# Grouped one-hot operations, edge keys in two parts and two early loads in a four-layer graph network kernel

### What is the reference?

```python
h = x + segment_sum(x[src], dst)                                  # layer 0
y0 = relu(h @ new_w.T + lin_b)          # new_w comes from a small GRU step on a memory vector
msg = where(edge_type_2 == 0, x[src] @ W_data.T + b_data, x[src] @ W_control.T + b_control)
y1 = relu(segment_sum(msg, dst) + x @ W_self.T + b_self)          # layer 1
edge_sim = l2norm(edge_attr, axis=1) @ l2norm(question)           # layer 2
for _ in range(2):
    x = 0.5 * x + 0.5 * segment_sum(x[src] * edge_sim[:, None], dst) / max(degree, 1)
msg = x[src] @ W_msg.T + b_msg + edge_embed[clip(edge_type_9, 0, 8)]
y3 = gru_cell(segment_sum(msg, dst), x)                           # layer 3
# after each layer: x = layernorm(x + y)
```

### What was edited?

Operations on DVE that have the same form are grouped into one instruction with one more dimension: the three comparisons of `hot_block`, its three products, and the seven products of `rhs` (three and four). The features come from one comparison of a table `ftab`, which ScalarE now fills, with a constant pattern; ScalarE copies the fields for each half of the block by itself. ScalarE takes two thirds of the row sums instead of half. The edge keys and fields are computed in two parts, the chunks 0 to 3 before the loop and the rest at its step 0; the loads of the second part and of the question are issued from ScalarE's queue. Two pieces of the second part's ring are loaded ahead of the last block's rows. The small GRU step moves back by one step, the zeroing of `countsT` to after the last block.

```diff
+PARTS = [((0, 1), (1, 3)), ((4, NC - 5), (NC - 1, 1))]
+EARLY = 2
 # sync queue
             for n, a in enumerate((dst, src, ty2, ty9)):
-                for c, k in ((0, 1), (1, NC - 2), (NC - 1, 1)):
+                for c, k in PARTS[0]:
...
-            sp.dma_start(q_bc[:, :], quest...).then_inc(S["ld_q"], 16)
...
+                if b == NB - 1:
+                    sp.wait_ge(S["dots_done"], 2 * NC)
+                    for k in range(2):
+                        sp.wait_ge(row_out[k], 48 * 3)
+                    for k in range(EARLY):
+                        load(0, 0, k)
                 if 0 <= b < NB:
                     sp.wait_ge(S["set_out"], 2 * SETS * (b + 1))
...
 # ScalarE
-            for o, i in small:
+            act.dma_start(q_bc[:, :], quest...).then_inc(S["ld_q"], 16)
+            for o, i in small[0:4]:
                 act.dma_start(o, i).then_inc(S["ld_w"], 16)
+            for n, a in enumerate((dst, src, ty2, ty9)):
+                for c, k in PARTS[1]:
+                    act.dma_start(ei[:, n, ...], edge_dram(a, c, k)).then_inc(S["ld_edges2"], 16)
+            for o, i in small[4:]:
+                act.dma_start(o, i).then_inc(S["ld_w"], 16)
...
-                    nc.scalar.copy(fb[:, b % 2, :, :, :], slots[:, 0:6, b % 2, :].unsqueeze(3).to_broadcast([128, 6, NS, 4]))
-                    nc.scalar.copy(t9s[:, b % 2, :], slots[:, T9, b % 2, :]).then_inc(S["slots_read"], 1)
+                    for h, batch in enumerate(batches(b)):
+                        nc.scalar.copy(fields(b, h), slots[:, 0:6, b % 2, batch.start:batch.stop].unsqueeze(3).to_broadcast([128, 6, len(batch), 4]))
+                    nc.scalar.copy(ftab[:, b % 2, :, 0], slots[:, CTL, b % 2, :])
+                    nc.scalar.copy(ftab[:, b % 2, :, 3:12], slots[:, T9, b % 2, :].unsqueeze(2).to_broadcast([128, NS, 9])).then_inc(S["slots_read"], 1)
...
-                    for j in range(JS[m] // 2):
+                    for j in range(JS[m] * 2 // 3):
 # DVE
+            def edge_part(k):      # edge_keys and edge_fields, on the columns of PARTS[k] alone
...
-                for f in range(7):
-                    last = v.tensor_tensor(quads(rhs[:, f, 0:w, :], 4), quads(one, 4),
-                                           fq[:, c % 2, f, 0:w, :].unsqueeze(2).to_broadcast([B, w, KEYS // 4, 4]), ALU.mult)
+                for lo, hi in ((0, ALL), (ALL, 7)) if w == JM else [(f, f + 1) for f in range(7)]:
+                    last = v.tensor_tensor(rhs[:, lo:hi, 0:w, :].rearrange("p f t (a b) -> p f t a b", b=4),
+                                           quads(one, 4).unsqueeze(1).to_broadcast([B, hi - lo, w, KEYS // 4, 4]),
+                                           fq[:, c % 2, lo:hi, 0:w, :].unsqueeze(3).to_broadcast([B, hi - lo, w, KEYS // 4, 4]), ALU.mult)
...
-                v.tensor_scalar(featc[:, u, :, 1], fb[:, u, CTL, :, 0], 0.0, None, ALU.is_gt)
-                v.tensor_scalar(featc[:, u, :, 0], fb[:, u, CTL, :, 0], 0.0, None, ALU.is_equal)
-                v.tensor_tensor(featc[:, u, :, 3:12], t9s[:, u, :]..., iota_bf[:, 0:9]..., ALU.is_equal).then_inc(S["feat_done"], 1)
+                v.tensor_tensor(featc[:, u, :, :]..., ftab[:, u, :, :]..., fpat[:, :, :]..., ALU.is_equal).then_inc(S["feat_done"], 1)
...
-                    v.tensor_tensor(hot[ALL], numbers, field(ALL), ALU.is_equal).then_inc(S["hot_all"], 1)
-                    v.tensor_tensor(hot[SRC], numbers, field(SRC), ALU.is_equal)
-                    v.tensor_tensor(hot[CTL], numbers, field(CTL), ALU.is_equal)
+                    v.tensor_tensor(hot[:, ALL:SRC + 1], numbers, field[:, ALL:SRC + 1], ALU.is_equal).then_inc(S["hot_all"], 1)
                     dve.wait_ge(S["hot_all"], turn + 1)
-                    for k in (HI, MID, LO):
-                        last = v.tensor_tensor(hot[k], hot[ALL], field(k), ALU.mult)
+                    last = v.tensor_tensor(hot[:, LO:HI + 1], hot[:, ALL].unsqueeze(1).to_broadcast([128, 3, nt, 32, 4]), field[:, LO:HI + 1], ALU.mult)
                     last.then_inc(S["hot_full"], 1)
...
+                if i == FIRST:     # the question's norm: waits for ld_q and for ScalarE's square root
+                    ...
                 if i == -2:
-                    edge_keys()
-                if i == -1:
-                    edge_fields()
+                    edge_part(0)
...
-                    v.tensor_reduce(dots[:, n % 2, w // 2:w], ...)
-                if i == -1:
+                    v.tensor_reduce(dots[:, n % 2, w * 2 // 3:w], ...)
+                if i == 0:
                     memory_gru()
+                    edge_part(1)
```

More of the change, by code:

```diff
@@ L141, in program @@
         LO, MID, HI, ALL, CTL, SRC, T9 = range(7)
-        ohk = [at(A_OHK + n * 5376, [6, NT, 128], BF16) for n in range(2)]
         ei = at(A_OHK, [4, T], I32, B)
@@ L147, in program @@
         countsT = sb("countsT", [128, N])
+        fb = countsT[:, 2048:2672].bitcast(BF16).rearrange("p (u n) -> p u n", u=2)
+        featc = countsT[:, 2672:2984].bitcast(BF16).rearrange("p (u s f) -> p u s f", u=2, f=F)
         wtr = countsT[:, 0:2048].rearrange("p (a n) -> p a n", a=2)
@@ L154, in program @@
         fq = sb("fq", [B, 2, 7, JM, 4], BF16)
-        fb = sb("fb", [128, 2, 6, NS, 4], BF16)
-        t9s = sb("t9s", [128, 2, NS], BF16)
-        featc = sb("featc", [128, 2, NS, F], BF16)
+        ftab = sb("ftab", [128, 2, NS, F], BF16)
+        fpat = sb("fpat", [128, NS, F], BF16)
         simv = sb("simv", [B, T])
@@ L190, in program @@
         frow = sb("frow", [B, F])
[L191 to L194, removed]
+        fkey, fdo, fso, fdb, fsbl, fdg, fsk, ft2, ft9, ftmp = (at(A_STS + n * T, [T], F32, B) for n in range(10))
+        kb, same, same_tri = (at(A_STS + 10 * T + n * B, [B], F32, B) for n in range(3))
+        ohoff = at(A_STS + 10 * T + 3 * B, [B], BF16, B)
+        rhs12 = at(A_STS + 10 * T + 4 * B, [NB, F], BF16, B)
         counts = sb("counts", [B, NB, FN])
@@ L221, in program @@
         mark = sb("mark", [1, 1])
+        mark2 = sb("mark2", [1, 1])
         bank_sets = [ctx.enter_context(nc.psum_tensor(f"banks{i}", [128, 3, 512], F32)) for i in range(2)]
@@ L233, in program @@
         nov_p = gx[0:1, 440:441]
-        names = """ld_edges ld_x ld_w ld_q iota_done consts keys_done fields_done attr_dead square_done prod_done dots_done
+        names = """ld_edges ld_edges2 ld_x ld_w ld_q iota_done consts keys_done fields_done attr_dead square_done prod_done dots_done
             norm_in norm_out recip_done sims_done fq_done oh_ready table_done ranked rhs_ready routed slots_read slots_out feat_done hot_all
@@ L239, in program @@
             tile_ready keyrow same_ready tile_sums idx_ready tile_done over_zero over_zero_b over_in over_used fbv
-            counts_psum counts_sb acc_free h_ready lin_ready lin_free xc_ready sq_ready sd_in sd_ready
+            counts_psum counts_sb counts_full acc_free h_ready lin_ready lin_free xc_ready sq_ready sd_in sd_ready
             x_ready split_ready t_ready t_free tr_ready tr_free msg_ready m_ready gates_ready rz_ready n_in n_ready
@@ L251, in attr_dram, with hots, fields, edge_dram @@
             return attr[B * AT[c]:B * AT[c + 1], :].rearrange("(p j) d -> p j d", p=B)
+        def hots(h, batch):
+            return at(A_OHK + 5376 * h, [6, len(batch), 128], BF16)
+        def fields(b, h):
+            first, second = (len(a) * 24 for a in batches(b))
+            return fb[:, b % 2, h * first:first + h * second].rearrange("p (k s f) -> p k s f", k=6, f=4)
+        def edge_dram(a, c, k):
+            return a[B * AT[c]:B * AT[c + k]].rearrange("(c p j) -> p c j", p=B, j=JS[c])
         def bucket_of(s):
@@ L270, in _, with load @@
             for n, a in enumerate((dst, src, ty2, ty9)):
-                for c, k in ((0, 1), (1, NC - 2), (NC - 1, 1)):
-                    sp.dma_start(ei[:, n, AT[c]:AT[c + k]].rearrange("p (c j) -> p c j", j=JS[c]),
-                                 a[B * AT[c]:B * AT[c + k]].rearrange("(c p j) -> p c j", p=B, j=JS[c])).then_inc(S["ld_edges"], 16)
-            sp.dma_start(q_bc[:, :], quest.partition_broadcast(B).rearrange("p a d -> p (a d)")).then_inc(S["ld_q"], 16)
+                for c, k in PARTS[0]:
+                    sp.dma_start(ei[:, n, AT[c]:AT[c + k]].rearrange("p (c j) -> p c j", j=JS[c]), edge_dram(a, c, k)).then_inc(S["ld_edges"], 16)
+            def load(n, g, k):
+                m, turn = PASSES[n][0], (n * G + g) * G + k
+                to = ring[:, turn % RING, 0:PIECE] if m == SIM else ring[:, turn % RING, 0:ROW // 2].bitcast(BF16)[:, 0:PIECE]
+                sp.dma_start(to.rearrange("p (b n) -> p b n", n=GW), dense_g[m][:, g * GB:(g + 1) * GB, k * GW:(k + 1) * GW])\
+                    .then_inc(piece_in[turn % RING], 16)
             for i in range(FIRST, LAST):
@@ L319, in _ @@
                             sp.wait_ge(S["piece_used"], turn - RING + 1)
```

(139 more changed lines are left out.)

5 lines of the change are left out of this document (removed).

### What did one profiled run look like?

How to read it: one execution, slowest core, us unless ns; L and a number is a source line. 1 busy time by engine, 2 the same in 40 slices (tenths; PEclk the granted TensorE clock), 3 DMA queues, 4 the chain that set the end, 5 groups by cost and what they waited for, 6 DMA issues and landing times.

```text
span 1532.9 us, 21977 instructions
## 1 busy us (share of the span) xinstructions
PE 1198.2 (78%) x8769; PEld 855.4 (56%) x8769; DVE 825.4 (54%) x1302; ACT 560.9 (37%) x2048; POOL 90.3 (6%) x163
## 2 busy tenths in 40 slices
PE   0257776776666565675999999999999999999994
PEld 0135554554444343453677666777766666666672
DVE  2899999999999999993232100121100022422233
ACT  1658686867777686561100100000000000003223
POOL 0111010101010211100000000000000000000000
PEclk9978787877878787887999999999999999999997
DMA  6355655556463533346556566546788888754430
GB/s 107 98 128 185 236 200 179 214 165 231 135 225 126 212 132 135 152 171 223 151 167 183 160 187 190 173 140 223 268 286 293 289 287 292 273 175 123 130 110 17
DMA packets 137011, 282.50 MB, mean 184 GB/s; under 512 B 18567, under 2 KB 89980, under 8 KB 130678
## 3 DMA queue, kind: packets, MB, share of 16 engines
q1 hardware_dynamic: 132674, 271.33, 52.7%
q10 hardware_dynamic: 4204, 9.32, 2.5%
HBM read 199.03 MB, written 81.60 MB: 183 GB/s over the span
## 4 chain that ended last, share of the span: by engine, by line
PE 51%; DVE 39%; ACT 3%; issue 3%; SPq 2%; DMA 1%; ACTq 0%; DVEq 0%
PE banks L678 44%; DVE arena L938 9%; DVE arena L897 6%; DVE arena L963 4%; DVE arena L935 3%; DVE arena L933 3%; DVE arena L934 3%; DVE arena L893 2%; SPq L272 2%; DVE arena L886 2%; DVE r_t L888 2%; ACT arena L491 1%; PE banks L691 1%; DVE arena L905 1%; DVE r_t L911 1%
## 5 line engine op out<-in xcount | busy, mean ns | idle before, releaser
L678 PE MATMUL banks<-arena 125*128 125x375 bf16 (+3 forms) x3500 | 548.8, 316 | 33.8 <-ACT arena L491 18.3
L678 PEld LDWEIGHTS banks<-arena 125*128 125x128 bf16 (+1 forms) x3500 | 382.6, 110 | 194.2 <-ACT arena L491 26.2
L592 PE MATMUL banks<-arena 128*128 128x375 bf16 x650 | 235.3, 373 | 122.9 <-issue 100.7
L411 ACT CAST arena<-banks 128x750 bf16<-128x750 f32 (+1 forms) x225 | 167.6, 745 | 139.1 <-PE banks L595 135.8
L491 ACT COPY arena<-banks 128x375 f32<-128x375 f32 (+1 forms) x60 | 22.2, 423 | 442.4 <-PE banks L678 442.4
L594 PE MATMUL banks<-arena 128*128 128x125 bf16 x650 | 159.6, 246 | 0.0
L595 PE MATMUL banks<-arena 128*128 128x125 bf16 x650 | 159.5, 245 | 0.0
L592 PEld LDWEIGHTS banks<-arena 128*128 128x128 bf16 x650 | 73.1, 112 | 139.4 <-issue 107.1
L938 DVE TENSOR_TENSOR arena<-arena,fb 128x1664 bf16<-128x1664 bf16 (+2 forms) x150 | 144.3, 1016 | 0.0
L678 PE MATMUL banks<-arena,xa 125*128 125x375 f32 x500 | 133.8, 426 | 4.2 <-ACT arena L491 4.2
L572 PE MATMUL gx<-arena 125*128 125x364 bf16 x425 | 86.2, 365 | 59.0 <-DVE arena L897 59.0
(11 more groups left out here) (196 smaller groups left out, 1393.1 us busy)
## 6 DMA issues: line engine op xcount, KB each, us to landing
arena<-sim_sum SPq DMA_DIRECT2D x50, 1562.5 KB, 6.6
arena<-count_all SPq DMA_DIRECT2D x75, 781.2 KB, 4.4
sim_sum<-arena SPq DMA_DIRECT2D x25, 1562.5 KB, 8.8
arena<-in_edge_attr SPq DMA_DIRECT2D x24, 952.0 KB
count_all<-arena SPq DMA_DIRECT2D x25, 781.2 KB, 3.4
count_ctrl<-arena SPq DMA_DIRECT2D x25, 781.2 KB, 5.0
arena<-count_ctrl SPq DMA_DIRECT2D x25, 781.2 KB, 4.4
countsT<-in_L_gnn_wt_w ACTq DMA_DIRECT2D x16, 512.0 KB, 7.3
```

The lines of the kernel that those rows point to most:

```text
L411: nc.scalar.copy(st_c[b % 2][:, :, lo:hi, :], ps[:, 0:hi - lo, B:3 * B].rearrange("p c (m n) -> p m c n", n=B)).then_inc(S["set_out"], 1)
L592: nc.tensor.matmul(to[:, 0:3 * B].rearrange("p (k n) -> p k n", n=B), hot[:, SRC, i, :], hot[:, HI:CTL + 1, i, 0:B], start=first, stop=Fal ...
L678: last = nc.tensor.matmul(acc[h][:, 0:HALF[h]].rearrange("p (b n) -> p b n", n=B), lhs, piece[:, lo:hi, r, :], start=(s == 0 and p3 == 0), ...
```

### What were the times without the change?

| | |
|---|---|
| time, median of three (lowest to highest) | 1533.42 us (1531.05 to 1534.92) |
| profiled execution, its own time / span | 1534.67 / 1532.9 us |
| busy over the span: PE, DVE, ACT, POOL | 78%, 54%, 37%, 6% |
| 200 to 300 us: PE, DVE, ACT busy, granted clock | 70.26, 98.69, 74.69 us of 100; 0.80 |
| 422.20 to 426.80 us (routing): granted clock | 0.63 |
| first square on ACT; first `rank_chunk` on DVE | 34.00; 64.59 us |
| row sum on DVE, mean of one: 9 rows of 128 / 5 rows | 1.353 / 0.821 us |
| `t9s` copy on ACT, clearing of the slots on ACT | 0.19, 0.31 us |
| first matmul of the second part | 710.86 us |

### What happened to the run time?

Run time went down by 0.97%.

The changed kernel takes 1518.92 us (median of four, 1517.49 to 1519.34) against 1534.14 us (1531.05 to 1534.92) of the kernel before on the same chip: a ratio of 0.9903, 95% interval 0.9886 to 0.992. It is 15.2 us faster, 1.0%. The profiled execution took 1517.49 us, its span is 1515.6 us; the two profiled executions lie 17.3 us apart, a little more than the medians.

The account below looks back on a forecast made before the run. The prediction took DVE to bound the first part and summed 1533.4 - 13 - 14 + 4 = 1510 us, or 1485 with a better routing clock or no DVE wait. It predicted 1508 us, between 1483 and 1527.

Parts of the forecast that it names:

- a gain of 13 us in the block loop: Block loop: 0.5 to 0.6 us saved a block, left by the chain from `rhs` through routing and copies to one-hots.
- a gain of 14 in the passage to the second part: Between the parts: two pieces loaded early let the third start at about 711 us, when the first did, saving 14 us.
- a loss of 4 in the head: Head: edge loads now on ScalarE, part 0 of the keys on top, part 1 in DVE's way at step 0; 4 us lost.
- DVE bounds the block loop: First part of the kernel: DVE is the limit, busy 98.7 us of 100, a block taking about 24.95 us.
- The gross saving of 1.6 us a block: Block loop on DVE: savings of 0.53, 0.35, about 0.3 and 0.4 us, together 1.6 a block, 38 over 24 blocks.
- The one-hots' 0.53: Block loop on DVE: four fewer instructions in each half of a block save 0.53 us a block.
- the fixed cost of an instruction, 0.07 us: DVE: an instruction costs about 0.07 us beyond its elements, from products of 3.01 us at 1792 elements, 2.61 at 1536.
- the way to a slower kernel that the prediction named: Block loop: grouped comparisons and products at twice the time an element, about 11 us a block, near 1770 us; slower 0.05.
- DVE will wait about 1 us a block: Block loop: two more ScalarE copies behind routing, about 0.5 us, and DVE 0.4 us earlier make DVE wait about 1 us.
- its first square root stays near 33 us: Head: edge loads hold their queue 6.69 us an array, now on ScalarE, so ScalarE's first root stays near 33 us.

### Why was the prediction right in sum and wrong in its terms?

The prediction was 1508 us, between 1483 and 1527, faster with 0.92; measured was 1518.92. Faster is right, by 15.2 us where 25 was expected. The main cause of the measured outcome is the block loop on VectorE (DVE), 28 us shorter by the starts in the two traces; most of that is given back in the head of the kernel, 22 us, where the new edge loads hold ScalarE's queue for 33.8 us. The three terms of the prediction were each off: a gain of 13 us in the block loop was 28, a gain of 14 in the passage to the second part was 11, and a loss of 4 in the head was 22. That the sum still fell inside the range was luck: 15 us too little for the loop's gain and 18 too little for the head's loss cancelled.

- **DVE bounds the block loop.** Right. It is busy 98.4 us of 100 after, and a block takes 23.68 us against 24.95. With the grouped operations taken apart again the kernel took 1534.2 us, 15.3 more than changed; with the row sums shared half and half as before, 1526.93, 8.0 more. Together these are 23 of the loop's 28 us. The rest fits the single feature comparison, 0.24 us a block, which was not tried alone.
- **The gross saving of 1.6 us a block.** By the chains of waits it was 1.29: 0.29 for the one-hots, 0.35 for `rhs`, 0.24 for the features, 0.41 for the sums. The one-hots' 0.53 was the mis-sized term. The prediction took the fixed cost of an instruction, 0.07 us, from two lengths of one form, and counted all four instructions saved in each half of a block. But grouping three products gave 0.05 us (3.01 to 2.96, 2.61 to 2.56), and grouping three comparisons about 0.1. In `rhs`, where five instructions on 884 elements go, the 0.07 us each did arrive. The rate of an element held, so the way to a slower kernel that the prediction named didn't come.
- **"DVE will wait about 1 us a block" for routing and copies.** Wrong, and this is the step that made the block loop's term too small. The prediction saw the feature comparison start at 427.80 us, close to the end of ScalarE's copies and its clearing of the slots, and took the coincidence for a wait. There were signs against it. The clearing ended only at 427.90 us, after the comparison had begun; and one block earlier it had ended at 401.39 us, 1.46 before the comparison. The block near 427 us was one of the slow ones: its routing took 4.48 us where most others took 2.82, at a mean granted clock of 0.63, between the two levels of 2.4 and 1.2 GHz, after TensorE had idled 1.94 us. The slow routing cost no time: the next block's routing began 24.95 us later, as in the blocks around it. And the program counts otherwise: the copies of step `i` are of block `i - 1`, the one-hots of block `i - 2`, so DVE waits for the copies of the step before. After the change DVE starts at 314.17 us while the copies still run. With one more copy of 0.68 us behind the routing, which by the predicted chain would cost 16 us, the kernel took 1520.91 us, and a block 23.68 us as before.
- **The head: a loss of 4 us, "its first square root stays near 33 us".** Wrong in size. The prediction had the cause, that the loads hold the queue that issues them, but priced it with the 6.69 us an array of a queue with no large load beside it. On ScalarE's queue the four arrays took 33.8 us, the loads of `dst` alone 16.15, while the sync queue's attribute loads ran beside them; before the change `dst` took 7.73. The Trainium skill says in DMA: Bandwidth & Descriptors, section Issuing engines are not separate DMA queues, that loads from different issuing engines share the same 16 DMA engines and interleave. The trace agrees: a load of `dst` takes 7.73 us without a second stream of large loads, 16.15 us beside one. The prediction also left out the weights' loads behind them in the queue, until 43.1 us, and the table load of 1.28 us. So the square root came at 44.42 us, not 33. Then DVE has 5.7 us more of waits for ScalarE than before, and 16.4 us of the second part of the keys, before it ranks the second of the 26 chunks of edges. With these loads on the sync queue the kernel took 1500.29 us; with the keys in one part and the loads as before, 1502.6. So the head's new form costs 16 to 19 us of measured time, and moving these loads off ScalarE's queue is enough to get that back. In the second of these runs the third chunk still starts 3.9 us later than before the change; the longer waits for ScalarE there (9.8 us against 4.05) are the candidate, not tried alone.
- **The passage: 14 us.** Right in kind, 11 measured. The third piece of the second part starts when the first did before, less 3 us. The missing term is the cost of the early loads: the last store of sums takes 11.78 us instead of 8.12. Without the early loads it takes 8.18 us, the third piece starts 12.3 us later, and the kernel took 1528.83 us, 9.9 more than with them.

### What carries over to other kernels?

Before a start that coincides with another engine's end is called a wait, look which instance the wait counts, and look at a second block: a chain read from one slow block cost this forecast half of its largest term. A load made of many short runs keeps its queue, and the engine that owns the queue, busy for as long as the runs take, and longer beside other transfers; put it where that engine has nothing to do and where no load that is needed sooner stands behind it. In a loop that one engine fills to 98%, small savings on that engine do add up to the end.

### What did the runs show of the hardware?

GpSimd (POOL) was held up by the longer DVE instructions. Its clamp of the norms (L354 before, L383 after) reads and writes 17 elements a partition. From 200 to 600 us, groups by line: busy time, mean ns of one, before and then after.

```profile
L354 POOL TENSOR_SCALAR norm<-ssq 125x17 f32<-125x17 f32 x16 | 4.1, 258 | 0.2 <-DVE dots L968 0.2
```

```profile
L383 POOL TENSOR_SCALAR norm<-ssq 125x17 f32<-125x17 f32 x17 | 48.6, 2859 | 0.0
```

It took 258 ns and now takes 2,859, about the length of the grouped comparison beside it (2.77 to 2.97 us). With the grouped operations taken apart again it takes 1,059 ns, about the length of one comparison alone (1.04 us):

```profile
L383 POOL TENSOR_SCALAR norm<-ssq 125x17 f32<-125x17 f32 x16 | 16.9, 1059 | 0.0
```

In the loop four other steps of POOL run beside DVE's row sum, in 0.2 to 0.3 us each. At 640 us, where DVE has no row sum left, they take 10.9 us in a row after the change, and ScalarE's next eviction waits for them. Before, and with the operations taken apart, the same four took 3.7 us. From the chain of waits after:

```profile
640.58 2.60 POOL sim L373
...
648.72 2.74 POOL sim L376
651.66 0.78 ACT arena L445
```

The Trainium skill says in SBUF — State Buffer, section SBUF: two separate sides, that VectorE and GpSimd share a pair of ports, and that between a VectorE operation with two SBUF inputs and a GpSimd operation that reads SBUF the one that comes second waits for the whole instruction of the other. The trace agrees: each of the four POOL steps ends within 0.1 us of a grouped DVE instruction, 2.7 to 2.8 us apart. In the loop the longer step need not cost time, since POOL sits idle about 17 us a block; what it costs the kernel at the loop's end no run shows.
